# First attention: three and three PSUM banks with exponentials per head, and the small jobs spread over the slots

## The chip, the cores and the metric

The kernel runs on one core of a Trainium2 chip. The metric is the device time of one execution in microseconds; the median of the runs of the kernel before is 375.82 us. Engines are called by their names: TensorE (PE in the rows), VectorE (DVE), ScalarE (ACT), GpSimd (POOL), SyncE (SP), which issues the transfers.

## The reference

Two gated blocks over 8 batches of a 128 x 256 activation. Each block is a cross attention and a feed-forward part, with a layer norm ahead of each and a gate (tanh of a parameter) on each sum. The change is in the attention of the first block; in short:

```
q = Wq @ norm(x) + bq ; k = Wk @ ctx + bk ; v = Wv @ ctx + bv    # 16 heads of 8 channels, 256 positions
dot  = mask * (q . k / sqrt(8)) - (1 - mask) * 1e6
out  = sum_s softmax(dot)[t, s] * mask * v[s]                     # per head
x    = x + tanh(g) * out
```

Behind it come a feed-forward part with quantised activations and weights (256 to 1024 to 256), a causal attention with 16 heads of 16 channels, and a mixture of 8 experts of which 2 count for each token.

## The kernel before, in words

All engines run programs written out by hand, synchronised by semaphores; each engine works strictly in the order of its own code. The first attention is a software pipeline over `LAST + 1 = 12` steps `i`, each of `NP = 8` slots `u`, with one pair of heads in a slot. A batch `b` goes through it like this.

- In step `b` TensorE projects q and k (`project_qk`) into the two halves of PSUM bank 7. ScalarE reads them into `nat` with the biases and makes the high bf16 parts (`evac_qk`); GpSimd and ScalarE make the middle and low parts (`split`, `middle_parts`). SyncE stores the parts to memory (`qk_rows`) and loads them back as stacks `qst` and `kst`, in which each head has 64 rows: q and k in three bf16 parts, the masks, and two rows for the maxima.
- In step `b + 2` TensorE makes the scores of each of the 16 heads (`scores_for_max`, L1079), two matmuls into one bank, in turn in banks 0 and 1, and VectorE takes the row maxima (`row_max`, L738). Scores of head n wait until the reduction of head n - 2 is done.
- In step `b + 3` the maxima are transposed (`turn_maxima`, L1093, slot 1), read out by ScalarE (L535), stored and loaded back into the stack (`store_maxima`, `load_maxima`), all in SyncE's order. In slot 4 TensorE projects v into bank 7 (`project_v`, L1066); ScalarE reads it, GpSimd spreads it into `vz` (`spread_v`).
- `FIRST = 30` slots behind the start, so from slot 6 of step `b + 3`, TensorE makes the scores again, transposed and with the maxima taken off inside the matmul (`scores_less_max`, L1108): four matmuls for a pair of heads, into banks 2 and 3, or 4 and 5. ScalarE takes one exponential of 1024 columns over both banks (`exps`, L528). Two slots later TensorE multiplies with the values into bank 6 (`weigh_values`, L1124, 4 matmuls of float32, which the trace counts as 8).
- In step `b + 5`, slot 2, TensorE swaps the sums of the exponentials to the rows of their outputs, into bank 7 (`swap_sums`, L1139). VectorE takes the reciprocal behind row maximum 6 (`recip_sums`, L754), GpSimd makes the output and adds it to x (`attn_out`), and VectorE takes the statistics for the next norm behind row maximum 12 (`stats_x0`).

Bank 7 is thus used in turn by both projections, the transposed maxima, v and the swapped sums; its users wait for one another by semaphores. Between the reductions VectorE also quantises the feed-forward weights (`quantise_weights`: w1 in step 9, w2 in step 10), and ScalarE sums their magnitudes at the ends of steps 6 and 7 (L503). At the end of step 4 VectorE computes the gates (L843, L846). A step here is named by `i`; step 7 is the one in which the maxima of batch 5 are made. In steps 10 and 11 no scores for maxima are left; VectorE then works on quantised weights and inputs for the feed-forward part, which begins with L858.

## Time and profile before

| | before |
|---|---|
| median of 3 runs | 375.82 us (374.91 to 378.21) |
| profiled execution | 375.47 us, span 373.7 us |
| TensorE, VectorE busy | 80%, 79% of the span |
| ScalarE, GpSimd busy | 50%, 32% |

The profile is that of one execution. Its page gives busy time by engine and by group of instructions; the trace behind it gives the same for any stretch, what each engine waited for, and the instructions in order of time. "L738" is line 738 of the kernel before. In a row in order of time, the number in brackets is the idle time of the engine ahead of the instruction, and what ended it. PEld is TensorE's weight load, which can run beside its matmuls.

### The profile page before, as it was taken

To read this page: it belongs to the slowest core of one execution; us is meant where nothing else is said; L and a number is where in the kernel's file an instruction comes from. 1 tells how busy PE (TensorE), PEld (TensorE's weight loads), DVE (VectorE), ACT (ScalarE), POOL (GpSimd) and SP (SyncE) were. 2 spreads that over 40 slices of the span, in tenths; PEclk is the share of its full clock that TensorE was granted. 3 is DMA by queue.
4 is the path that set the end of the run, shared out by engine and by line. 5 is a ranking of instruction groups with operands and counts; after the bars stand their busy time and mean duration, and the time that the engine had idled before them with its cause. 6 is when DMAs were issued, how large, how long until landed. Compare 5 with 4: busy or idle time off the path is not lost.

```text
span 373.7 us, 5932 instructions
## 1 busy us (share of the span) xinstructions
PE 297.7 (80%) x2072; PEld 148.6 (40%) x2082; DVE 294.5 (79%) x598; ACT 185.6 (50%) x267; POOL 119.6 (32%) x184
## 2 busy tenths in 40 slices
PE   2268799789878887967477767888988799999994
PEld 1122244234333332323245633555446544444441
DVE  1749778777878899798999886889897487888885
ACT  2022266557768556756355445556675233332331
POOL 1822413253566334564438942122220100000000
PEclk9999999699999999999889898999999979999997
DMA  6588483746844000060000020000000000000000
GB/s 178 183 218 248 132 265 124 228 145 177 250 154 113 6 4 2 6 224 3 0 3 0 8 106 1 2 1 3 2 0 2 0 3 0 14 14 14 29 16 29
DMA packets 34886, 27.14 MB, mean 73 GB/s; under 512 B 2936, under 2 KB 34184, under 8 KB 34600
## 3 DMA queue, kind: packets, MB, share of 16 engines
q1 hardware_dynamic: 34856, 26.75, 23.2%
q8 instruction: 17, 0.28, 0.3%
q14 instruction: 13, 0.11, 0.1%
HBM read 19.27 MB, written 8.20 MB: 73 GB/s over the span
## 4 chain that ended last, share of the span: by engine, by line
PE 41%; DVE 34%; DMA 8%; issue 7%; ACT 5%; SPq 2%; POOL 2%; ACTq 0%; DVEq 0%; POOLq 0%
PE PS L1328 15%; DVE m L738 8%; PE PS L1079 5%; DVE recip_z L754 4%; DVE m L906 3%; PE PS L1124 3%; DVE qst L907 3%; PE PS L1246 3%; DMA maxima<-mrows 2%; PE PS L1275 2%; DVE amax L864 2%; DVE wide L858 2%; PE PS L1108 2%; PE PS L1371 2%; PE PS L1139 2%
## 5 line engine op out<-in xcount | busy, mean ns | idle before, releaser
L738 DVE TENSOR_REDUCE m<-PS 128x2 f32<-128x512 f32 x128 | 82.5, 684 | 25.9 <-PE PS L1079 24.3
L528 ACT ACTIVATE wide<-PS 128x1024 f32<-128x1024 f32 x64 | 64.4, 1019 | 26.9 <-PE PS L1108 26.7
L1079 PE MATMUL PS<-kst,qst 64*128 64x256 bf16 x256 | 53.4, 311 | 17.9 <-DVE m L738 16.2
L1124 PE MATMUL PS<-wide,vz 128*32 128x256 f32 x512 | 41.8, 399 | 4.3 <-ACT wide L528 2.2
L690 ACT ACTIVATE hr<-hr 128x512 f32<-128x512 f32 x32 | 20.2, 630 | 41.0 <-DVE hr L972 41.0
L1079 PEld LDWEIGHTS PS<-kst,qst 64*128 64x128 bf16 x256 | 16.5, 99 | 55.8 <-DVE m L738 44.5
L1328 PE MATMUL PS<-w1f,xt 128*128 128x512 f32 x64 | 34.5, 623 | 0.0
L1328 PE MATMUL PS<-w2f,xt 128*128 128x512 f32 x64 | 33.6, 607 | 0.0
L1108 PE MATMUL PS<-qst,kst 64*128 64x256 bf16 x256 | 31.7, 283 | 2.1 <-DMA qst<-maxima 2.1
L972 DVE TENSOR_TENSOR hr<-PS,wide 128x512 f32<-128x512 f32 x32 | 22.1, 690 | 9.8 <-PE PS L1328 8.6
L1016 DVE SCALAR_TENSOR_TENSOR acc<-hr,gates,acc 128x256 f32<-128x256 f32 x56 | 26.9, 481 | 1.2
L644 ACT ACTIVATE qst<-qst 128x1024 f32<-128x1024 f32 x16 | 16.9, 1054 | 20.2 <-DVE qst L907 20.2
L906 DVE TENSOR_REDUCE m<-PS 128x8 f32<-128x1024 f32 x16 | 19.5, 1220 | 8.2 <-PE PS L1246 8.2
L391 POOL TENSOR_TENSOR rest<-nat,parts 128x512 f32<-128x512 f32 x8 | 9.3, 1162 | 43.4 <-ACT parts L516 42.4
L1275 PE MATMUL PS<-ident,qst 128*128 128x128 f32 x128 | 17.2, 278 | 5.7 <-ACT wide L651 5.4
L1049 PE MATMUL PS<-xn,wq 128*128 128x256 f32 x16 | 8.2, 605 | 15.3 <-DVE xn L721 9.0
L907 DVE TENSOR_TENSOR qst<-PS,m 128x1024 f32<-128x1024 f32 x16 | 19.6, 1225 | 0.5
L382 POOL TENSOR_SCALAR var_eps<-mv 128x1 f32<-128x1 f32 x32 | 7.7, 240 | 37.0 <-DVE mv L718 36.6
L651 ACT ACTIVATE wide<-PS 128x1024 f32<-128x1024 f32 x16 | 16.4, 1026 | 6.2 <-PE PS L1275 6.2
L1328 PEld LDWEIGHTS PS<-w2f,xt 128*128 128x128 f32 x64 | 12.6, 197 | 16.3 <-issue 16.3
L383 POOL TENSOR_TENSOR rstd<-var_eps,power 128x1 f32<-128x1 f32 x32 | 18.2, 569 | 2.7
L1246 PE MATMUL PS<-kst,nat 64*128 64x512 f32 x64 | 19.0, 673 | 0.0
(142 smaller groups left out, 537.5 us busy)
## 6 DMA issues: line engine op xcount, KB each, us to landing
qst<-qk_rows SPq DMA_DIRECT2D x8, 512.0 KB, 4.1
kst<-qk_rows SPq DMA_DIRECT2D x8, 512.0 KB, 5.5
qk_rows<-parts SPq DMA_DIRECT2D x8, 384.0 KB, 2.7
qk_rows<-parts SPq DMA_DIRECT2D x8, 256.0 KB, 3.1
qk_rows<-parts SPq DMA_DIRECT2D x8, 128.0 KB, 3.0
gate_mask<-in_mask_rows SPq DMA_DIRECT2D x1, 1024.0 KB, 9.0
w1f<-in_w_t SPq DMA_DIRECT2D x1, 1024.0 KB, 7.6
w2f<-in_w_t SPq DMA_DIRECT2D x1, 1024.0 KB, 7.8
```

The costliest lines, as they stand in the source:

```text
L528: act.activation(prob[:, u % 4, :], PS[:, bank:bank + 2, :].rearrange("p a f -> p (a f)"), ACT.Exp, scale=SCALE0).then_inc(S["prob_ready"], 1)
L738: dve.tensor_reduce(m32[:, :, e, pr], PS[:, e, :].rearrange("p (w s) -> p w s", w=2), AX.X, ALU.max, negate=True).then_inc(S["s_max"], 1)
L906: link(dve.tensor_reduce(m1[:, b % 2, hf, :], s, AX.X, ALU.max))
L907: dve.tensor_tensor(dif[:, b % 2, hf * NH2:(hf + 1) * NH2, :], s, m1[:, b % 2, hf, :].unsqueeze(2).broadcast_to([P, NH2, P]), ALU.subtract)\
L972: dve.tensor_tensor(hb[:, n % 2, :], PS[:, n % 4, :], eb[:, 512 * c:512 * (c + 1)], ALU.add)\
L1016: dve.scalar_tensor_tensor(out=acc[:, b % 2, :], in0=h, scalar=g, in1=acc[:, b % 2, :], op0=ALU.mult, op1=ALU.add).then_inc(S["e_acc"], 1)
L1079: mm = pe.matmul(PS[:, e, tt * F:(tt + 1) * F], qst[head, z, pr, tt * P:(tt + 1) * P], kst[head, z, pr, :], start=True, stop=True)
L1108: mm = pe.matmul(PS[:, 2 + 2 * (u % 2) + e, st * F:(st + 1) * F], kst[head, z, pr, st * P:(st + 1) * P], qst[head, z, pr, :], start=True, ...
L1124: mm = pe.matmul(PS[32 * j:32 * j + 32, 6, what * F:(what + 1) * F], w[:, c0:c0 + 32], p, start=(g == 0), stop=(g == 7), skip_group_check= ...
L1246: mm = pe.matmul(PS[:, 2 * hf + q, :], qt[rows, b % 2, hf, :], kz[rows, b % 2, hf, :, :].rearrange("p v s -> p (v s)"), start=False, stop= ...
L1275: mm = pe.transpose(PS[:, 4 + h // 4, (h % 4) * P:(h % 4 + 1) * P], dif[:, b % 2, hf * NH2 + h, :], ident[:, :])
L1328: mm = pe.matmul(PS[:, q, :], xt[:, b, c, :], ew[c][:, 2 * q:2 * q + 2, :].rearrange("p e d -> p (e d)"), start=(c == 0), stop=(c == FC - 1))
```

## The change

Three kinds of edit in the first attention. Rings: the scores for the maxima use three single banks (0 to 2) in turn, and the scores less the maxima three single banks (3 to 5), one head in each; the exponential is taken per head. Both counters, `t_ps` and `prob_ready`, count heads instead of pairs. Places: from step 3 on the key projection is one slot behind the query projection and waits until ScalarE has read the query projection; the maxima go from slot 1 to 2, v from slot 4 to 3, the swap from slot 2 to 5, the reciprocal from place 6 to 12, the statistics from place 12 to place 2 of the next step. Waits and orders: GpSimd spreads v ahead of the output, and a new semaphore `o_gated` frees the tile `ozs` before the reciprocal is there.

```diff
+    RING = 3
-        V_PLACE, MAXIMA_PLACE, Z_PLACE = 4, 1, 2
-        RECIP_AT = 6
+        K_PLACE, MAXIMA_PLACE, V_PLACE, Z_PLACE = 1, 2, 3, 5
+        RECIP_AT = 12
+        APART = 2
+
+        def k_place(i):
+            return K_PLACE if i > APART else 0
...
-                link(pool.tensor_tensor(attn[:, :], ozs[:, F:2 * F], gate_odd[:, b, :], ALU.mult))
+                pool.tensor_tensor(attn[:, :], ozs[:, F:2 * F], gate_odd[:, b, :], ALU.mult).then_inc(S["o_gated"], 1)
+                pool.wait_ge(S["o_gated"], b + 1)
...
+                if 3 <= i < NB + 3:
+                    spread_v(i - 3)
                 if 5 <= i < NB + 5:
                     attn_out(i - 5)
-                if 3 <= i < NB + 3:
-                    spread_v(i - 3)
...
-            def evac_qk(b):
-                act.wait_ge(S["qk_ps"], b + 1)
-                if b:
-                    act.wait_ge(S["split_ready"], b)
+            def evac_q(b):
+                act.wait_ge(S["q_ps"], b + 1)
+                if b <= APART:
+                    act.wait_ge(S["k_ps"], b + 1)
+                if b:
+                    act.wait_ge(S["rest_ready"], b)
                 act.activation(nat[:, 0:F], PS[:, 7, 0:F], ACT.Identity, bias=bq[:, 0:1]).then_inc(S["nat_ready"], 1)
+
+            def evac_k(b):
+                act.wait_ge(S["k_ps"], b + 1)
...
             def exps(b, u):
-                n = NP * b + u
-                act.wait_ge(S["t_ps"], n + 1)
-                if n >= 4:
-                    act.wait_ge(S["o_ps"], n // 2 * 2 - 2)
-                bank = 2 + 2 * (u % 2)
-                act.activation(prob[:, u % 4, :], PS[:, bank:bank + 2, :].rearrange("p a f -> p (a f)"),
-                               ACT.Exp, scale=SCALE0).then_inc(S["prob_ready"], 1)
+                pairs = NP * b + u
+                if pairs >= 4:
+                    act.wait_ge(S["o_ps"], pairs // 2 * 2 - 2)
+                for e in range(2):
+                    n = 2 * pairs + e
+                    act.wait_ge(S["t_ps"], n + 1)
+                    act.activation(prob[:, u % 4, 2 * F * e:2 * F * (e + 1)], PS[:, RING + n % RING, :],
+                                   ACT.Exp, scale=SCALE0).then_inc(S["prob_ready"], 1)
...
-                    act.wait_ge(S["o_scaled"], b)
+                    act.wait_ge(S["o_gated"], b)
+                    act.wait_ge(S["z_ps"], b)
...
-                    if k == 12 and 5 <= i < NB + 4:
-                        stats_x0(i - 5)
+                    if k == 2 and 6 <= i <= LAST:
+                        stats_x0(i - 6)
+                    if k == 12 and i == LAST:
+                        stats_x0(NB - 2)
...
+            def project_k(b):
                 if b == 1:
                     pe.wait_ge(S["ld_ctx2"], 16)
-                if b:
-                    pe.wait_ge(S["nat_ready"], 2 * b)
-                if b >= 4:
+                if b > APART:
+                    pe.wait_ge(S["nat_ready"], 2 * b + 1)
                     pe.wait_ge(S["v_evac"], b - 3)
...
-                if n >= 2:
-                    pe.wait_ge(S["s_max"], n - 1)
+                if n >= RING:
+                    pe.wait_ge(S["s_max"], n - RING + 1)
...
-            def scores_less_max(b, u):
-
-                n = NP * b + u
-                if u == 0:
+            def scores_less_max(b, u, e):
+
+                n = 2 * (NP * b + u) + e
+                if u == 0 and e == 0:
                     pe.wait_ge(S["m_stacked"], 32 * (b + 1))
-                if n >= 2:
-                    pe.wait_ge(S["prob_ready"], n - 1)
+                if n >= RING:
+                    pe.wait_ge(S["prob_ready"], n - RING + 1)
...
-                        project_qk(i)
+                        project_q(i)
+                    if u == k_place(i) and i < NB:
+                        project_k(i)
                     at = pair_at(i, u, FIRST)
                     if at:
-                        scores_less_max(*at)
+                        scores_less_max(*at, 0)
                     if 2 <= i < NB + 2:
                         scores_for_max(i - 2, 2 * u)
+                    if at:
+                        scores_less_max(*at, 1)
```

On TensorE a step with projections began like this before: both projections (L1049, L1050), a pair's scores less maxima (L1108), scores for a maximum (L1079), value product (L1124), the next head's scores, and in slot 1 the maxima's transpose (L1093).

```order
L1049 MATMUL PS<-xn,wq 128x256
L1050 MATMUL PS<-cs,wk 128x256
L1108 MATMUL PS<-qst,kst 128x256 x4
L1079 MATMUL PS<-kst,qst 128x256 x2
L1124 MATMUL PS<-wide,vz 32x256 x4
L1079 MATMUL PS<-kst,qst 128x256 x2
L1108 MATMUL PS<-qst,kst 128x256 x4
L1079 MATMUL PS<-kst,qst 128x256 x2
L1124 MATMUL PS<-wide,vz 32x256 x4
L1079 MATMUL PS<-kst,qst 128x256 x2
L1093 MATMUL PS<-ident_b,mparts 32x128 x2
```

Now the same place reads as follows; L1064 and L1072 are the projections, L1130 the scores less maxima, L1101 the scores for a maximum, L1146 the value product.

```order
L1064 MATMUL PS<-xn,wq 128x256
L1130 MATMUL PS<-qst,kst 128x256 x2
L1101 MATMUL PS<-kst,qst 128x256 x2
L1130 MATMUL PS<-qst,kst 128x256 x2
L1146 MATMUL PS<-wide,vz 32x256 x4
L1101 MATMUL PS<-kst,qst 128x256 x2
L1072 MATMUL PS<-cs,wk 128x256
L1130 MATMUL PS<-qst,kst 128x256 x2
L1101 MATMUL PS<-kst,qst 128x256 x2
```

The key projection has moved behind the first slot, and the scores less maxima of a pair stand on both sides of the scores for a maximum.

On VectorE, the stretch behind the last maxima (step 10) was before: the maxima's parts, the reciprocal, three passes over the second weights, and the first input norm.

```order
L745 CAST mparts<-m 128x2x16
L747 TENSOR_TENSOR mparts<-m,mparts 128x2x16
L754 RECIPROCAL recip_z<-PS 128x256
L773 TENSOR_SCALAR w2f<-w2f,wscale 128x2048
L775 TENSOR_SCALAR w2f<-w2f 128x2048
L777 TENSOR_SCALAR w2q<-w2f 128x2048
L721 TENSOR_SCALAR xn<-xs,mv,rstd 128x256
```

Now it is this, with the lines of the changed kernel.

```order
L760 CAST mparts<-m 128x2x16
L762 TENSOR_TENSOR mparts<-m,mparts 128x2x16
L732 BN_STATS stats<-xs 128x6
L733 BN_AGGR mv<-stats 128x2
L788 TENSOR_SCALAR w2f<-w2f,wscale 128x2048
L790 TENSOR_SCALAR w2f<-w2f 128x2048
L792 TENSOR_SCALAR w2q<-w2f 128x2048
```

The statistics of batch 4 have come here, and the reciprocal has gone behind the weights and the first quantised input.


## Rows read from the trace of the kernel before

**Rows 1.** The page's head and its first part: busy time, share, instructions.

```profile
span 373.7 us, 5932 instructions
...
PE 297.7 (80%) x2072; PEld 148.6 (40%) x2082; DVE 294.5 (79%) x598; ACT 185.6 (50%) x267; POOL 119.6 (32%) x184
```

**Rows 2.** Stretches: length, busy PE, PEld, DVE, ACT, POOL, granted clock, DMA share, GB/s.

```profile
68.05:86.25 18.20, 16.01 (x132) 6.91 (x136) 13.08 (x23) 8.79 (x12) 7.72 (x10) 0.81 0.74 220
86.25:102.00 15.75, 13.94 (x147) 6.46 (x150) 12.70 (x21) 12.32 (x16) 8.53 (x12) 1.00 0.64 196
102.00:118.30 16.30, 14.02 (x152) 6.20 (x152) 13.17 (x21) 12.87 (x18) 10.76 (x17) 1.00 0.57 171
118.30:134.75 16.45, 13.68 (x141) 6.18 (x140) 14.10 (x24) 10.66 (x16) 6.33 (x11) 1.00 0.01 3
134.75:151.90 17.15, 13.15 (x142) 5.71 (x142) 16.76 (x24) 9.53 (x12) 6.90 (x11) 1.00 0.02 4
151.90:180.20 28.30, 20.16 (x199) 8.08 (x196) 23.55 (x60) 16.69 (x23) 14.02 (x18) 1.00 0.24 76
```

**Rows 3.** Waits between 36 and 150 us: total, times, longest.

```profile
PEld PS L1079 <- DVE m L738: 35.9, 51, 2.4
...
DVE m L738 <- PE PS L1079: 19.6, 35, 2.0
```

**Rows 4.** VectorE in order of time, step 7: start, us, instruction, idle before it.

```profile
102.92 1.89 DVE L738 TENSOR_REDUCE m<-PS 128x2 f32<-128x512 f32 x3 [0.20 <-PE PS L1079]
...
106.66 0.69 DVE L738 TENSOR_REDUCE m<-PS 128x2 f32<-128x512 f32 x1 [0.98 <-PE PS L1079]
108.26 0.69 DVE L738 TENSOR_REDUCE m<-PS 128x2 f32<-128x512 f32 x1 [0.91 <-PE PS L1079]
108.86 1.75 DVE L754 RECIPROCAL recip_z<-PS 128x256 f32<-128x256 f32 x1
```

**Rows 5.** TensorE in order of time: two value products with a slot between.

```profile
96.53 0.64 PE L1124 MATMUL PS<-wide,vz 128*32 128x256 f32 x8
...
97.71 0.64 PE L1124 MATMUL PS<-wide,vz 128*32 128x256 f32 x8
```

**Rows 6.** ScalarE in order of time, start of step 7.

```profile
100.40 1.90 ACT L503 ACTIVATE hr<-w1f 128x2048 f32<-128x2048 f32 x1
...
102.29 1.01 ACT L528 ACTIVATE wide<-PS 128x1024 f32<-128x1024 f32 x1
103.19 0.47 ACT L510 ACTIVATE nat<-PS,bq 128x256 f32<-128x256 f32 x1
103.55 0.48 ACT L511 ACTIVATE nat<-PS,bk 128x256 f32<-128x256 f32 x1
```

**Rows 7.** Groups by line and shape: the copy of 512 columns.

```profile
L549 ACT ACTIVATE ozs<-PS 128x512 f32<-128x512 f32 x8 | 4.8, 594 | 0.0
```

**Rows 8.** VectorE and TensorE in order of time behind step 9.

```profile
154.28 1.76 DVE L754 RECIPROCAL recip_z<-PS 128x256 f32<-128x256 f32 x1 [2.40 <-PE PS L1139]
...
153.11 1.13 PE L1139 MATMUL PS<-ozs,swap_z 128*128 128x256 f32 x4
...
156.27 0.71 PE L1066 MATMUL PS<-wv,cs 128*128 128x128 f32 x4
...
162.46 0.64 PE L1124 MATMUL PS<-wide,vz 128*32 128x256 f32 x8 [2.17 <-POOL vz L412]
```

**Rows 9.** Busy time by stretch, and TensorE in order of time, around 68 us.

```profile
66.00:69.00 3.00, 0.90 (x12) 0.42 (x8) 2.96 (x5) 2.74 (x5) 1.06 (x1) 1.00 0.39 109
69.00:72.00 3.00, 3.00 (x20) 0.88 (x18) 1.68 (x3) 0.66 (x2) 0.17 (x1) 0.51 1.17 308
...
68.82 0.44 PE L1079 MATMUL PS<-kst,qst 64*128 64x256 bf16 x2 [2.10 <-DVE m L738]
```

**Rows 10.** The chain that ended last, in order of time, around 55 us.

```profile
55.30 4.21 DMA maxima<-mrows
...
59.82 1.47 DMA qst<-maxima
```

63 lines of the change are left out of this document (35 added, 28 removed).

## Prediction

> **What bounds the kernel now.** I read the first part of the page, then the busy time by step, then the waits between 36 and 150 us, then the instructions of one step in order. The span is 373.7 us; over it TensorE is busy for 297.7 us and VectorE for 294.5 [rows 1]. The change touches only the first attention, so only its stretch matters. A step begins where VectorE starts the maxima of a new batch, and takes 16 such reductions (L738): 18.20, 15.75, 16.30, 16.45 and 17.15 us for the steps 5 to 9, then 28.30 us until the feed-forward part begins [rows 2].
>
> In step 6 VectorE is busy for 12.70 of 15.75 us and TensorE for 13.94, in step 7 for 13.17 and 14.02 of 16.30 [rows 2]. Neither is full: they wait for each other. TensorE's weight loads waited 35.9 us in 51 places for a reduction, and the reductions 19.6 us in 35 places for scores [rows 3]. This is what two banks make: scores of head n need the reduction of head n-2 finished, and everything behind them in TensorE's order waits too. Step 9 differs: VectorE is busy for 16.76 of 17.15 us there [rows 2], because the weights are quantised in it. Looser coupling can't shorten that step.
>
> The largest holes of VectorE in step 7 are 0.98 and 0.91 us [rows 4], and each follows a crowd elsewhere. Ahead of the first, ScalarE has the weight sum, an exponential and both evacuations one behind the other [rows 6], then the high parts and the next exponentials, and TensorE waits for one of these. The second is the sum swap, which takes TensorE 1.13 us at once (its like: [rows 8]). Right behind it the reciprocal holds VectorE for 1.75 us [rows 4], while only two tiles of scores can be made ready.
>
> **The ring of maxima scores, two banks to three.** No instruction is added. Free-running reductions start 0.60 us apart (three in 1.89 us, one is 0.69) [rows 4], and an unhindered slot of TensorE, two heads, takes 1.18 us from one value product to the next [rows 5]. So the two are matched, at 1.20 against 1.18, and a step loses time only to extras. A third tile puts up to 0.60 us more work before VectorE in each of them.
>
> **The ring of exponential scores, two pairs of banks to three single banks.** This is four heads before and three after. The 64 exponentials of 1024 columns become 128 of 512. By start-to-start times one of 1024 takes 0.90 us (102.29 to 103.19) and one of 256 columns 0.36 (103.19 to 103.55) [rows 6], so 256 columns cost 0.18 and one of 512 should take 0.54: a pair 1.08 instead of 0.90, 1.4 us in a step of eight pairs. No exponential of 512 columns from PSUM stands in the trace; the nearest row is the copy of that shape, 594 ns alone [rows 7], and 0.54 behind another is within it. Bounds for a pair are 0.90 (nothing lost) and 1.19 (two copies with no overlap). ScalarE's 12.32 us of step 6 become 13.7, below the 15.75 [rows 2], so its cover is its own idle time; against a step of 14.2 it is nearly gone. TensorE's order stays as good: scores of heads on rows 0 to 63 and on rows 64 to 127 alternate as before, and eight matmuls of 256 columns fit between two value products [rows 5].
>
> **The small jobs, one per slot.** Placing a step from these durations, with TensorE's start of the query projection as 0, I get the ends of slots 0 to 7 at 1.8, 4.3, 5.8, 8.0, 9.2, 11.8, 13.0 and 14.2 us. Eight slots are 9.4; two projections are the swap's size, 1.1; swap 1.1; value projection 0.7 [rows 8]; transposes 0.2. That is 12.5. The rest is two waits. The key projection now waits until ScalarE has read the query projection, behind two exponentials: the projection's slot would have it at 1.8 and gets it at 2.55, 0.8 us. Behind it on TensorE stand the scores of slot 1 and all after. In slot 3 the second half of the exponential scores waits 0.3 us for the head three before, since ScalarE has the key evacuation, high parts and maxima in those slots. VectorE's 13 us fit into 14.2, the reciprocal at place 12 included, because three tiles stand ready behind it. GpSimd's new order (value spread, then output) has its gated sum ready 0.6 us before ScalarE needs the tile again.
>
> **Step by step.** Step 6: 15.75 to 14.2, 1.5 saved. Step 7: ScalarE starts it 1.9 us late, because it first sums the first weights (1.90 us) [rows 6]; before, the projections were already made by then, now the key projection stands behind it, and the step becomes 15.7: 0.6 saved. Step 8 has no projections; its late start costs nothing more by slot 3, and VectorE's scale work fits: 14.3, I take 14.85, so 1.6 saved. Step 9 is VectorE's: 0.
>
> Step 5 lasts 18.20 us, 2.2 more than the mean of steps 6 and 7, since TensorE runs it in part at its low level. It was busy for 0.90 of 3.00 us, standing 2.10 us behind the gates that VectorE computes, and then ran at a granted 0.51, so 1.2 GHz, in a stretch that it fills [rows 9]; by step 5's mean grant of 0.81 [rows 2] this held for 0.19 x 18.2 / 0.5 = 6.9 us. After the change one more score tile, its exponential scores and a value product go into that hole and it is cut in two by the key projection's wait; the longer half is then about 0.8 us. I take it that the clock stays up: 18.2 to 14.2, 4.0 saved.
>
> Against it stands the start. In steps 3 and 4 the first exponential scores of a batch wait for a transfer chain: 4.21 us until the maxima are written [rows 10], and another 1.5 us back. The maxima's transpose sits one slot later, 1.2 us, and what the third bank and the single projection save ahead of it is mostly eaten in the wait; I put step 5's start 0.6 us later.
>
> The tail: after step 9 VectorE stands 2.40 us for the swap at 151.9 to 154.3, and TensorE 2.17 us for the value spread [rows 8]. With the reciprocal behind the weights, and the spread ahead of the output on GpSimd, both holes close, but the statistics of batch 4 come into this stretch (0.6 us) and the next reciprocal may come up to 0.6 us early for its sum, as exponentials are slower there. Bounds are 0 and 2.4 saved; I take 1.2.
>
> **Sum.** 4.0 - 0.6 + 1.5 + 0.6 + 1.6 + 0 + 1.2 = 8.3 us. The profiled execution took 375.47 us around its 373.7 of span, 0.35 under the median 375.82 of the runs shown. 375.47 - 8.3 = **367.2 us**. The feed-forward part and all behind it start earlier and keep their length.
>
> **The rivals.**
> *The clock falls again* (in step 5, or elsewhere once). For it: an idle hole stays at the same place, and three banks in turn still leave small holes. Against it: the hole is shorter. It costs the 2.2 us above: 369.4; two such stretches 371.6. The Trainium skill, "TensorE: Matmul & The Clock Gate", section "A second HAM failure mode: psum-queue depth-cycling", says that cycling through PSUM banks with micro-idles between matmul groups makes the clock go back and forth between its levels. By that rule, the worst case is this rival; the trace agrees only in part, as the steps 6 to 9 have the same small holes and are granted 1.00.
>
> *ScalarE becomes the bound.* 13.7 us is my figure for it; with 1.19 for a pair it is 14.6, and the key projection's and maxima's waits grow with it. The gains of steps 6 to 8 halve (1.8 lost) and the tail's goes, since two steps of it run at the pace of exponentials (1.2 lost), and step 5's shrinks by 1: 371.2.
>
> *VectorE's floor is reached.* All waits above vanish into the third bank; steps 5 to 8 take about 13.2, VectorE's busy time in step 7: a further 1.0 in three of them and 1.6 in step 8: 362.6.
>
> *Slower: three heads are too few.* In each slot the second half of the scores needs the exponential of the first half of the slot before. If ScalarE lags by one slot in general, TensorE waits there, between the maxima scores and the value product, and VectorE starves. At 0.4 us in 30 of the 56 slots of steps 3 to 9 it costs 12 us: 379.2. It decides from 0.15 us in each of the 56 slots, 8.4 us. Against it: value products of every second slot already need the pair just before, and ScalarE is idle for 3.4 us of steps 6 and 7 each [rows 2].
>
> **How the numbers follow.** Forecast 0.50; clock falls 0.20; ScalarE bound 0.12; VectorE's floor 0.08; three heads too few 0.07; nothing that counts (gains eaten by waits that I don't see) 0.03. A difference under 1% is about what a measurement of this kernel can't tell from none; that is 372.1 to 379.6 us. Forecast, clock and floor lie below it, and of the ScalarE rival most: 0.84 faster, 0.10 same, 0.06 slower. The range must hold 8 in 10: from the floor's 362.5 to 372.5, where the ScalarE rival and two low stretches end.
>
> **What would show it.** Right: steps 6 and 8 at 14 to 15 us between the first reductions, step 9 at 17; the reductions' wait for scores between 36 and 150 us down from 19.6 to below 10 us; no granted 0.5 around 69 us; no hole of over 1 us on VectorE behind step 9; exponentials about 0.61 us each and 0.54 apart. Wrong: a wait of TensorE on exponentials in most slots; the key projection waiting over 1.5 us in steps 5 and 6; a low stretch of the clock inside steps 5 to 9; the transfer of the maxima ending over 1 us later than now in steps 3 and 4.

## The result, and the profile of the changed kernel

The changed kernel takes 365.72 us (median of 4 executions, 361.58 to 373.48) against 375.99 of the kernel before on the same chip. The ratio is 0.962, 95% interval 0.954 to 0.969; ratios, here and below, leave out executions in the chip's slower state, and medians do not. On two other chips the ratio was 0.978 (0.971 to 0.985) and 0.975 (0.967 to 0.983). So it is faster on all three, by 8.8 to 10.5 us of the medians, though on the two other chips the interval does not exclude a gain of under 2%. The two executions behind the first ratio, 361.58 and 362.22 us, lie under my 367.2 and just under my range.

Four executions of the changed kernel were profiled, and two more of the kernel before. The first one is the slowest of all, 373.48 us. I read it beside the third (362.85 us), in which TensorE's clock does not fall before 170 us. The pages' heads, first the slowest, then the third:

```profile
span 371.7 us, 6016 instructions
PE 302.3 (81%) x2082; PEld 148.8 (40%) x2082; DVE 290.7 (78%) x598; ACT 190.4 (51%) x331; POOL 121.1 (33%) x184
```

```profile
span 361.0 us, 6016 instructions
PE 291.0 (81%) x2082; PEld 144.3 (40%) x2082; DVE 290.4 (80%) x598; ACT 190.5 (53%) x331; POOL 120.8 (33%) x184
```

Against [rows 1] VectorE has 4 us less of busy time although no instruction was taken from it, and ScalarE only 5 more. The busy time of the third execution in the steps 5 to 9 and behind them (columns as in [rows 2]):

```profile
69.83:84.25 14.42, 12.36 (x130) 5.38 (x126) 12.25 (x21) 10.80 (x22) 7.75 (x10) 1.00 0.65 205
84.25:99.08 14.83, 13.94 (x142) 6.33 (x142) 12.60 (x22) 12.13 (x24) 8.56 (x12) 1.00 0.68 204
99.08:114.80 15.72, 13.36 (x144) 6.01 (x144) 12.60 (x21) 13.02 (x26) 8.55 (x12) 1.00 0.65 191
114.80:129.29 14.49, 13.05 (x146) 5.96 (x150) 12.88 (x24) 10.95 (x23) 6.30 (x10) 1.00 0.24 65
129.29:145.50 16.21, 14.32 (x158) 5.48 (x152) 16.07 (x26) 11.90 (x24) 8.06 (x10) 1.00 0.02 4
145.50:171.58 26.08, 19.68 (x182) 8.04 (x178) 23.72 (x60) 16.11 (x32) 16.32 (x22) 0.98 0.27 82
```

and the fourth of these stretches, step 8, in the slowest execution:

```profile
114.28:134.66 20.38, 18.95 (x146) 7.67 (x150) 13.20 (x24) 10.95 (x23) 6.28 (x10) 0.67 0.17 47
```

Step 8 is 5.9 us longer there, at a mean grant of 0.67; VectorE and ScalarE do the same work in both. The waits of the third execution, 36 to 143 us, to be held against [rows 3]:

```profile
DVE m L753 <- PE PS L1101: 17.8, 28, 2.5
PEld PS L1101 <- DVE m L753: 17.2, 36, 1.2
```

The wait of TensorE's weight loads for reductions has halved (35.9 to 17.2 us). The reductions' wait for scores went only from 19.6 to 17.8, where I wanted under 10. From step 5 to the end of step 9 it fell from 13.0 to 8.3 us in the same view; 9.5 of the 17.8 now lie ahead of step 5.

All profiled executions by step. Each column is the distance between the first reductions of two steps; step 9 ends with its last reduction, the tail is from there to the feed-forward part, the rest is from there to the end. Worked out from the instructions in order of time:

| | 2 | 3 | 4 | 5 | 6 | 7 | 8 | 9 | tail | rest |
|---|---|---|---|---|---|---|---|---|---|---|
| before, first | 12.90 | 15.50 | 15.97 | 18.22 | 15.74 | 16.30 | 16.44 | 16.27 | 29.14 | 193.5 |
| before, second | 14.15 | 15.91 | 16.00 | 17.81 | 15.73 | 16.31 | 17.96 | 16.27 | 29.13 | 193.6 |
| before, third | 14.13 | 15.80 | 16.10 | 17.91 | 15.73 | 16.31 | 18.78 | 19.29 | 29.11 | 195.2 |
| changed, first | 12.83 | 14.33 | 18.10 | 14.14 | 15.28 | 15.72 | 20.38 | 15.30 | 27.00 | 194.7 |
| second | 13.79 | 14.05 | 17.57 | 14.11 | 14.82 | 15.72 | 21.43 | 15.29 | 27.00 | 189.6 |
| third | 13.22 | 14.47 | 18.13 | 14.42 | 14.83 | 15.72 | 14.49 | 15.30 | 26.99 | 189.5 |
| fourth | 14.04 | 14.13 | 17.66 | 13.87 | 14.83 | 15.72 | 14.49 | 15.29 | 26.99 | 189.4 |

Step 7 repeats to 0.01 us, the tail to 0.03; steps 8 and 9 and the rest differ within one kernel, by the clock.

### The profile page after: what moved, and what is told of

Its sections match the earlier page's. It is cut to its first block, busy times and chain, and to the rows that moved or that the text cites. A ratio compares the mean times of both kernels' runs of the same rounds, so it can differ in the third digit from the quotient of the medians.

```text
span 371.7 us, 6016 instructions
## 1 busy us (share of the span) xinstructions
PE 302.3 (81%) x2082; PEld 148.8 (40%) x2082; DVE 290.7 (78%) x598; ACT 190.4 (51%) x331; POOL 121.1 (33%) x184
## 4 chain that ended last, share of the span: by engine, by line
PE 42%; DVE 29%; DMA 8%; ACT 7%; issue 7%; SPq 4%; POOL 2%; ACTq 0%; DVEq 0%; POOLq 0%
PE PS L1356 16%; DVE m L753 5%; PE PS L1101 4%; PE PS L1146 3%; DVE m L923 3%; DMA maxima<-mrows 3%; DVE qst L924 3%; PE PS L1130 3%; PE PS L1274 2%; DVE recip_z L769 2%; PE PS L1303 2%; DVE amax L881 2%; DVE wide L875 2%; ACT wide L540 2%; SPq L267 2%
## 5 line engine op out<-in xcount | busy, mean ns | idle before, releaser
L753 DVE TENSOR_REDUCE m<-PS 128x2 f32<-128x512 f32 x128 | 81.0, 683 | 29.7 <-PE PS L1101 29.3
L540 ACT ACTIVATE wide<-PS 128x512 f32<-128x512 f32 x128 | 68.8, 597 | 28.7 <-PE PS L1130 28.1
L1101 PE MATMUL PS<-kst,qst 64*128 64x256 bf16 x256 | 52.8, 321 | 9.0 <-DVE m L753 4.6
L1146 PE MATMUL PS<-wide,vz 128*32 128x256 f32 x512 | 44.1, 419 | 1.8 <-ACT ozs L562 1.5
L1130 PE MATMUL PS<-qst,kst 64*128 64x256 bf16 x256 | 36.7, 292 | 3.4 <-DMA qst<-maxima 3.0
L1101 PEld LDWEIGHTS PS<-kst,qst 64*128 64x128 bf16 x256 | 18.8, 102 | 45.5 <-DVE m L753 27.2
L1356 PE MATMUL PS<-w1f,xt 128*128 128x512 f32 x64 | 35.5, 638 | 0.0
L387 POOL TENSOR_SCALAR var_eps<-mv 128x1 f32<-128x1 f32 x32 | 8.9, 277 | 41.5 <-DVE mv L733 41.1
L1303 PE MATMUL PS<-ident,qst 128*128 128x128 f32 x128 | 17.8, 285 | 4.8 <-ACT wide L666 4.6
L1064 PE MATMUL PS<-xn,wq 128*128 128x256 f32 x16 | 8.1, 600 | 16.4 <-DVE xn L736 8.8
L388 POOL TENSOR_TENSOR rstd<-var_eps,power 128x1 f32<-128x1 f32 x32 | 20.1, 627 | 2.7
L924 DVE TENSOR_TENSOR qst<-PS,m 128x1024 f32<-128x1024 f32 x16 | 19.6, 1224 | 0.5
L1130 PEld LDWEIGHTS PS<-qst,kst 64*128 64x128 bf16 x256 | 13.0, 97 | 16.2 <-issue 6.8
L666 ACT ACTIVATE wide<-PS 128x1024 f32<-128x1024 f32 x16 | 16.4, 1027 | 5.9 <-PE PS L1303 5.9
```

Source lines behind the costliest of these rows:

```text
L540: act.activation(prob[:, u % 4, 2 * F * e:2 * F * (e + 1)], PS[:, RING + n % RING, :], ACT.Exp, scale=SCALE0).then_inc(S["prob_ready"], 1)
L753: dve.tensor_reduce(m32[:, :, e, pr], PS[:, n % RING, :].rearrange("p (w s) -> p w s", w=2), AX.X, ALU.max, negate=True).then_inc(S["s_max ...
L924: dve.tensor_tensor(dif[:, b % 2, hf * NH2:(hf + 1) * NH2, :], s, m1[:, b % 2, hf, :].unsqueeze(2).broadcast_to([P, NH2, P]), ALU.subtract)\
L1101: mm = pe.matmul(PS[:, n % RING, tt * F:(tt + 1) * F], qst[head, z, pr, tt * P:(tt + 1) * P], kst[head, z, pr, :], start=True, stop=True)
L1130: mm = pe.matmul(PS[:, RING + n % RING, st * F:(st + 1) * F], kst[head, z, pr, st * P:(st + 1) * P], qst[head, z, pr, :], start=True, stop ...
L1146: mm = pe.matmul(PS[32 * j:32 * j + 32, 6, what * F:(what + 1) * F], w[:, c0:c0 + 32], p, start=(g == 0), stop=(g == 7), skip_group_check= ...
```

## The experiments

Medians are of 6 executions, and of 11 or 13 of the kernel before beside them, unless said otherwise.

**The two further profiles of each kernel** settle what belongs to a kernel and what to an execution.

> The changed kernel once more, unaltered. The profiled execution of it took 373.48 us and had a low stretch of TensorE's clock from 115 to 129 us, in step 8, while others took 361.6 and 362.2 us. Theory A (the rings and places work as forecast, and what spreads the times is where the clock is low): this one lies near 362 us when no low stretch falls between 60 and 150 us, with steps 5 to 8 at 14 to 15.7 us. Theory B (the extra gain over my 367.2 us comes from the parts behind the first attention): steps 5 to 9 as forecast, and the stretch from the feed-forward part on shorter than before's 193.5 us.

> The changed kernel, unaltered, on the chip of the other three: the measure for them. Theory: 362 to 373 us as before, median 365 to 366, with step 4 at 17.5 to 18.1 us and either a step 8 of 14 to 14.9 us with no low stretch of TensorE's clock in it, or one of 20 to 21.5 with it. Rival: the low stretch in step 8 belongs to every execution; then it shows again, and the median's 10 us under the kernel before would hold in spite of it.

> The changed kernel, unaltered, for a fourth profile. Theory: step 4 again at 17.5 to 18.1 us, step 6 at 14.8 to 15.3, step 7 at 15.7, the tail at 27.0, which were the same in all three so far; step 8 at 14.5 or 20.4 to 21.4, as the low stretch comes or not.

> The kernel before, unaltered, for a second profile. Theory: the low stretch in step 5 (step of 18.2 us, 1.8 to 2.4 over the mean of its neighbours) and the two late stretches (77.6 and 77.2 us against 76.0 and 75.0 in other executions) are matters of the single execution: at least one of the two further executions has a step 5 of 16 us or a late part of 76.0 or 75.0 us. Rival: all three come again each time; then they belong to the kernel, and the change took them away.

> The kernel before, unaltered, for a third profile; the same two theories as for the second.

Measured: the changed kernel 365.91 us (ratio 0.978), 365.11 (ratio 0.975) and a single 362.01; the kernel before 378.47 and 384.32, each once. The table has the profiles. The low stretch in step 5 came in all three executions of the kernel before, and in none of the four of the changed one. The low stretch in step 8 came in two of four of the changed kernel, and in the same step (from 123 us) in two of three of the kernel before. The rest took 193.5 us or more in all three of before, and 189.4 to 189.6 in three of four of the changed kernel. So the rival of the last two expectations held for the low stretch in step 5 and, in these three, for the length of the rest.

**Rings or places.** First the kernel before with `RING = 3`, both sets of banks and the exponentials per head, but all small jobs where they were. Then the changed kernel with the old two and two pairs of banks. Then the changed kernel with its six banks split otherwise. (The last two keep the wait of the query projection for the values' evacuation.)

> The kernel before with three and three banks and an exponential per head, all small jobs at their old places. Theory A (loose coupling is what counts, places share in it): steps 6 to 8 about 15 us instead of 16.2, no gain in the tail, so about 371 us; VectorE's holes at the sum swap shrink from 0.9 to 0.3 us. Rival (the crowded slots are the cause, the banks matter little): within 1% of before, 375 us. Rival (three heads for the exponentials are too few): over 377 us with waits of TensorE for exponentials.

> The changed kernel with the old rings: two banks for the maxima scores, two pairs of banks and one exponential per pair. Theory A: steps 6 to 8 about 15.3 us, since the sum swap and the reciprocal still find only two tiles ready, but the tail behind step 9 shorter by 1 to 2 us: about 371 us. Rival (places are all of it): 362 to 364 us. Rival (the places hurt without the third bank, by the key projection's new wait): 375 us or more.

```diff
-    RING = 3
+    RING_S, RING_T = 2, 4    # two banks for the maxima, four for the exponentials
```

> The changed kernel with two banks for the maxima scores and four single banks for the exponential scores, still one exponential per head. Against places_only it prices the smaller exponentials, against the changed kernel the third maxima bank. Theory A: the third maxima bank is worth 4 to 6 us, so about 367 us here and above the changed kernel; exponentials per head cost nothing or gain a little, since each starts as soon as its head's scores are there. Rival (three heads of exponential scores hold TensorE up): this one is as fast as the changed kernel or faster, 362 us or less.

Rings alone 371.69 us against 374.74, ratio 0.994 (0.987 to 1.000), an interval that reaches 1. Places alone 376.44, ratio 1.009 (1.004 to 1.015): about 1% slower. Two and four 373.86, ratio 1.002 (0.996 to 1.007), where I had about 367. The changed kernel on the same chip had 0.978. By these ratios the parts are about -2 and +3 us apart and -8 together, and with two banks for the maxima the same places are worth nothing in the total.

The steps show less of a puzzle. Steps 6 and 7 had the full grant in all of these profiled executions; the last column is the wait of TensorE's weight loads for reductions, 36 to 150 us:

| | step 6 | step 7 | both, against before | wait |
|---|---|---|---|---|
| before | 15.74 | 16.30 | | 35.9 |
| rings alone | 15.08 | 16.15 | -0.81 | 20.1 |
| places alone | 15.73 | 15.91 | -0.40 | 29.7 |
| two and four | 15.84 | 15.98 | -0.22 | 33.5 |
| changed, third | 14.83 | 15.72 | -1.49 | 17.2 |

Here each part helps alone, and the two together bring 0.28 us more than their sum. The third bank of the maxima is worth 1.27 us in the two steps (two and four against the changed kernel) and takes most of the wait away. What turns the totals around lies elsewhere. Step 4 took 18.54 us with the places alone and 18.90 with two and four. And both profiled executions have a low stretch of 17.1 us in step 9, which took 21.6 us for the changed kernel's 15.3. The mean grant of the executions behind the ratios was 0.949 for places alone and 0.970 for the kernel before beside them, about 15 us more at the low level; at 5.9 us for the 13.7 of low stretch in step 8 above, I estimate 6 to 7 us for that. So how much of the totals is coupling, and how much is where the clock was low, these runs do not separate. Two other expectations missed: with the rings alone the hole at the sum swap stayed at 0.91 us, where I had 0.3, and with the places alone the tail shortened by 0.5 us (28.61), where I had 1 to 2.

The row of the wait with two and four:

```profile
PEld PS L1103 <- DVE m L753: 33.5, 55, 1.7
```

**Which places.** The changed kernel with the key projection, maxima and values where they were; only the swap, the reciprocal, the statistics and GpSimd's order stay as changed.

```diff
-        K_PLACE, MAXIMA_PLACE, V_PLACE, Z_PLACE = 1, 2, 3, 5
+        K_PLACE, MAXIMA_PLACE, V_PLACE, Z_PLACE = 1, 1, 4, 5
-        APART = 2
+        APART = 7
```

> The changed kernel with the key projection beside the query projection, the maxima in slot 1 and the values in slot 4, so as before; the rings, the swap in slot 5, the reciprocal at place 12, the statistics in the next step and GpSimd's order stay as changed. The rings alone took about 3 us off, rings and all places 9 to 10. Theory: of the places it is the swap's and the reciprocal's that count (1.1 us of TensorE and 1.75 of VectorE, one behind the other in slots 2 and 3 before, beside the maxima and the projections); then this comes within 2 us of the changed kernel: 364 to 368. Rival: the even spread over all slots counts, and each piece pays a part; then it lies half way, 369 to 371. The steps behind step 9 (27.0 us against 29.1 from the last reduction to the feed-forward part) are expected at 27.0, since they hang on the swap's side.

367.19 us against 375.63, ratio 0.983 (0.978 to 0.989); the changed kernel beside it 365.11. This lies in the band of the first theory, but the ratio is 0.009 above the changed kernel's 0.975, about 3 us, and not within 2. Against the rings alone (0.994, on another chip) it is some 4 us better. So of what the places add to the rings more than half comes with the swap, the reciprocal, the statistics and GpSimd's order, which were not parted, and the rest with the other places. Its tail took 27.61 us, where 27.0 was expected. Its step 7 took 15.19 us, less than the changed kernel's 15.72, its step 8 16.10 with one short low stretch.

**GpSimd's order.** The output of a batch ahead of the spread of the values again, all else as changed.

```diff
+                if 5 <= i < NB + 5:
+                    attn_out(i - 5)
                 if 3 <= i < NB + 3:
                     spread_v(i - 3)
-                if 5 <= i < NB + 5:
-                    attn_out(i - 5)
```

> The changed kernel with GpSimd's two jobs in the order of the kernel before: the output of batch i - 5 ahead of the spread of the values of batch i - 3. Theory: with the reciprocal at place 12, in slot 6, the spread then ends behind it, later than the slot in which the first value product wants it (slot 0 of the next step); TensorE waits for the spread at every step, by 0.5 to 1.5 us in 6 or 7 steps: 5 us slower than the changed kernel, 370 to 372. The order of the two is then not an extra but what makes the reciprocal's place possible. Rival: the spread still ends in time, as the gated products of the output are ready early; within 1 us of the changed kernel.

391.59 us, ratio 1.045 (1.036 to 1.054): not 5 but 26 us slower than the changed kernel. GpSimd and TensorE in order of time, one step:

```profile
119.23 0.73 POOL L430 TENSOR_TENSOR attn<-attn,recip_z 128x256 f32<-128x256 f32 x1 [2.47 <-DVE recip_z L769]
120.04 0.73 POOL L432 TENSOR_TENSOR xs<-xs,attn 128x256 f32<-128x256 f32 x1
120.72 0.73 POOL L408 TENSOR_TENSOR vsb<-vsb,bv 128x256 f32<-128x256 f32 x1
121.54 1.24 POOL L417 TENSOR_SCALAR vz<-vsb,src_mask 128x128 f32<-128x128 f32 x2
```

```profile
122.88 1.08 PE L1146 MATMUL PS<-wide,vz 128*32 128x256 f32 x8 [2.70 <-ACT wide L540]
```

GpSimd stands 2.47 us for the reciprocal with the spread behind it; the spread ends at 122.78, and the value product starts at 122.88 after 2.70 us idle (the wait is put down to ScalarE, but GpSimd's end is what it follows by 0.1 us). Steps 6 to 9 take 17.8 to 19.6 us, the tail 37.6 for 27.0, and TensorE, idle in each step, is granted its low level again and again (mean 0.929 over the span). The order to which I gave no term of its own is what the reciprocal's place stands on.

**The key projection and the start.** `APART = 7` puts both projections side by side in all steps; `start_as_before` puts the key projection beside the query's and the maxima in slot 1 up to step 4.

> The changed kernel with both projections in slot 0 in all steps, evacuations too. Theory A (the key projection's wait for ScalarE costs 0.8 us a step, and 1.2 in step 7): without it steps 6 and 7 get shorter by 0.5 to 1 us unless ScalarE's crowd at the step's start comes back, which costs as much; so the same within 1%, 364 to 368 us. Rival (the split is a main part of the gain): 369 us or more.

> The changed kernel with steps 3 and 4 as before: the key projection beside the query projection up to step 4, and the maxima's transpose in slot 1 there. Step 4 took 18.1 and 17.6 us in the profiles of the changed kernel, against 15.97 before. Theory A (the transfer chain of the maxima starts one slot later while TensorE is still at its low level, and the scores wait for its end): the first reduction of step 5 comes 1.5 to 2.5 us earlier, at about 67 us, and the time falls by as much, to about 364 us. Rival (later steps take it up): the reduction comes earlier but the end does not.

Key beside query: 369.13 us, scattered from 362.16 to 376.0, ratio 0.978 (0.971 to 0.986); its step 4 took 15.38 us, step 7 15.65, step 8 14.49. Start as before: 367.90, ratio 0.983 (0.978 to 0.987); step 4 took 16.83. So the split of the projections costs about 2 us in step 4, of which 1 comes back in step 3 (15.39 us with both side by side, 14.25 in the changed kernel), and from step 5 on it neither costs nor gains: the wait for ScalarE that I had priced made no step longer by more than 0.1 us. The spread of these times is too wide to say whether the total is lower without it. Start as before did not reach the 364 us of its theory; its step 5 began at 68.1 us, where about 67 was expected and the changed kernel has 69.1 to 69.8. The maxima's place counts too, but not as I had it: with both projections side by side, steps 3 and 4 together took 31.4 to 31.5 us in the three kernels with the maxima in slot 1, and 30.6 and 30.8 in the two with them in slot 2.

What step 4 is made of shows on TensorE. Value products of eight matmuls in order of time, in the third execution of the changed kernel:

```profile
51.59 1.08 PE L1146 MATMUL PS<-wide,vz 128*32 128x256 f32 x8
...
55.25 1.08 PE L1146 MATMUL PS<-wide,vz 128*32 128x256 f32 x8
...
57.23 0.92 PE L1146 MATMUL PS<-wide,vz 128*32 128x256 f32 x8
```

and in the kernel before:

```profile
51.99 0.64 PE L1124 MATMUL PS<-wide,vz 128*32 128x256 f32 x8
```

1.08 us is the product at 1.2 GHz and 0.64 at 2.4: in the kernel with GpSimd's old order, the product of 1.08 us shown above stands in a stretch that the clock column grants 0.5. TensorE reached its upper level at 52.0 us before, when step 4 began, and at 57.9 us in the changed kernel, 6 us into it. (The column says 1.00 for both, since it knows nothing ahead of the first change; the times are those of its first record.) Five executions that are alike up to step 5 line up by how much of step 4 ran at the low level:

| low part of step 4 | 4.9 | 5.1 | 6.1 | 6.2 | 7.8 |
|---|---|---|---|---|---|
| step 4 | 17.57 | 17.66 | 18.10 | 18.13 | 18.80 |

The first four are the changed kernel, the last the one with the sums moved, below. That is 0.42 us for each us of low level, so that by 1.4 us, as in key beside query, I estimate 16.1: most of the lost time is the late rise. All eight profiled executions with the split start have 4.9 to 7.8 us of it, the ten others 2.8 or less. So the late rise goes with the split. A longer stand of TensorE is not what makes it: ahead of the first batch's scores less maxima it stood 2.58 us in the changed kernel and 1.58 before, but 2.99 in start as before, which had the upper level from 50.4 us. Here are the changed kernel, the kernel before and start as before:

```profile
47.12 0.62 PE L1130 MATMUL PS<-qst,kst 64*128 64x256 bf16 x4 [2.58 <-DMA qst<-maxima]
```

```profile
46.08 0.61 PE L1108 MATMUL PS<-qst,kst 64*128 64x256 bf16 x4 [1.58 <-DMA qst<-maxima]
```

```profile
46.37 0.61 PE L1133 MATMUL PS<-qst,kst 64*128 64x256 bf16 x4 [2.99 <-DMA qst<-maxima]
```

**The sums of the weights.** Both sums of magnitudes stood at the ends of steps 6 and 7, where the second is followed by the low stretch of step 8. Here they stand behind slot 5; a second kernel has this and the start as before, a third this and the key beside the query.

```diff
-                if i == 6:
-                    sum_magnitudes(0, w1f)
-                if i == 7:
-                    sum_magnitudes(1, w2f)
+                    if i in (6, 7) and u == 5:
+                        sum_magnitudes(i - 6, (w1f, w2f)[i - 6])
```

> The changed kernel with ScalarE's two sums of weight magnitudes moved from the ends of steps 6 and 7 to behind slot 5 of these steps, where the sum swap gives ScalarE idle time. In three profiled executions of the changed kernel the clock fell at 115 us, right behind the second sum. Theory A (the holes that ScalarE's late start makes are what brings the clock down in step 8, and they cost step 7 its key projection): step 7 near 14.5 us instead of 15.7, step 8 near 15 instead of 20 or 21 in the profile, and a median of 360 to 362 us against the changed kernel's 366. Rival (the hole behind VectorE's reciprocal alone brings the clock down): step 7 shorter, step 8 still 20 us, 364 to 366 us. Rival (any ScalarE delay only moves): no change.

> Both sums_inside and start_as_before in the changed kernel. Theory A: their gains add, 358 to 360 us. Rival (both only move where the clock is low): no better than the better of the two.

> The changed kernel with both sums of magnitudes behind slot 5 of steps 6 and 7, and the key projection beside the query projection in all steps (the split never happens). My theory: the split costs about 2 us in step 4 (17.6 to 18.1 us against 15.38 without it) and nothing else depends on it, and the second sum at the end of step 7 is what lets TensorE fall to 1.2 GHz in step 8 (20.4 or 21.4 us against 14.0). Then both edits together take 6 + 2 us off the changed kernel's runs that had the low stretch: median 359 to 362, step 8 at 14.0 to 14.5, step 4 at 15.4 to 15.6. Rival: where the low stretch falls is set by chance from run to run, so that the median lies at 362 to 370 as without the moved sums, with a spread of over 8 us. Second rival: with the sum inside steps 6 and 7 and the key projection at once behind it, ScalarE is late there and steps 6 and 7 grow by over 0.5 us each.

(The first of these texts speaks of three profiled executions of the changed kernel. There were two by then, with falls at 115.2 and 114.7 us; rings alone had one at 115.6.)

365.24 us (ratio 0.975, 0.970 to 0.980), 362.79 (0.968, 0.963 to 0.973) and 362.82 (0.972, 0.965 to 0.979). All three medians miss their bands of 360 to 362, 358 to 360 and 359 to 362. The third has step 4 at 15.71 and step 8 at 13.99, as expected; its step 6 is 0.5 us longer than the changed kernel's (15.33) and its step 7 0.4 shorter (15.32). None of the three profiled executions has a low stretch in step 8, against two of four of the changed kernel; but key beside query and start as before, in which the sums stand as in the changed kernel, have none either, so this does not show that the sums bring it. The first one's median is the changed kernel's within 1 us. The other two are about 2.5 us under it, the best seen here; the intervals overlap.

What precedes the fall in step 8, at 115.2 us, is two holes on TensorE. The changed kernel's first execution by stretches of 3 us (columns as in [rows 2]), and TensorE's instructions at the two holes:

```profile
112.00:115.00 3.00, 1.87 (x24) 0.71 (x26) 2.83 (x8) 3.00 (x6) 1.47 (x2) 1.00 0.50 137
115.00:118.00 3.00, 3.00 (x23) 1.35 (x26) 2.32 (x6) 1.65 (x5) 0.79 (x2) 0.53 0.83 213
```

```profile
112.69 0.27 PE L1101 MATMUL PS<-kst,qst 64*128 64x256 bf16 x1 [1.07 <-DVE m L753]
...
114.64 0.39 PE L1130 MATMUL PS<-qst,kst 64*128 64x256 bf16 x2 [0.43 <-ACT wide L540]
```

The first hole is the reciprocal at place 12, the second ScalarE's sum. The third execution has the same two holes, 1.07 and 0.44 us, and the clock stays up:

```profile
111.00:114.00 3.00, 1.93 (x30) 0.58 (x24) 3.00 (x4) 2.94 (x5) 2.67 (x4) 1.00 0.38 111
114.00:117.00 3.00, 2.56 (x29) 1.23 (x26) 2.83 (x7) 2.75 (x7) 0.20 (x1) 1.00 1.02 282
```

So the holes are at the place of the fall but do not decide it. Why the clock falls in one execution and not in the next was not found.

**VectorE beside GpSimd.** The kernel before with one edit: the passes over the second weights go behind the quantised inputs of step 10.

```diff
-                    if i == 10 and k in (7, 8, 9):
-                        quantise_weights(1, w2f, w2q, "w2_done", k - 7)
+                    if i == 10 and k in (13, 14, 15):
+                        quantise_weights(1, w2f, w2q, "w2_done", k - 13)
```

> The kernel before with one edit: the three passes over the second weights in step 10 stand behind the quantised inputs and the statistics (places 13 to 15) instead of ahead of them (7 to 9), away from GpSimd's output of batch 5. Theory (the two engines slow each other): the second and third pass take 1.16 to 1.26 us instead of 1.63, GpSimd's three additions and products beside them 0.72 to 0.77 instead of 1.55, 1.59 and 1.70, and the stretch from the last reduction to the feed-forward part shortens by up to 1 us, if no other GpSimd work meets them there. Rival: the durations are those of the passes themselves (the second of w2 has 2048 columns at 1.63 in any place); then nothing changes in them.

VectorE and then GpSimd in order of time, kernel before:

```profile
155.96 1.19 DVE L773 TENSOR_SCALAR w2f<-w2f,wscale 128x2048 f32<-128x2048 f32 x1
157.18 1.63 DVE L775 TENSOR_SCALAR w2f<-w2f 128x2048 f32<-128x2048 f32 x1
158.85 1.63 DVE L777 TENSOR_SCALAR w2q<-w2f 128x2048 bf16<-128x2048 f32 x1
```

```profile
156.19 1.55 POOL L424 TENSOR_TENSOR attn<-attn,recip_z 128x256 f32<-128x256 f32 x1 [3.71 <-DVE recip_z L754]
157.81 1.59 POOL L426 TENSOR_TENSOR xs<-xs,attn 128x256 f32<-128x256 f32 x1
159.36 1.70 POOL L403 TENSOR_TENSOR vsb<-vsb,bv 128x256 f32<-128x256 f32 x1
```

and with the passes moved:

```profile
165.24 1.23 DVE L775 TENSOR_SCALAR w2f<-w2f 128x2048 f32<-128x2048 f32 x1
166.50 1.23 DVE L777 TENSOR_SCALAR w2q<-w2f 128x2048 bf16<-128x2048 f32 x1
```

```profile
159.53 0.73 POOL L424 TENSOR_TENSOR attn<-attn,recip_z 128x256 f32<-128x256 f32 x1 [3.71 <-DVE recip_z L754]
160.34 0.72 POOL L426 TENSOR_TENSOR xs<-xs,attn 128x256 f32<-128x256 f32 x1
161.03 0.77 POOL L403 TENSOR_TENSOR vsb<-vsb,bv 128x256 f32<-128x256 f32 x1
...
165.37 2.40 POOL L383 TENSOR_TENSOR rstd<-var_eps,power 128x1 f32<-128x1 f32 x1
```

The same instructions take 1.23 instead of 1.63 us and 0.72 to 0.77 instead of 1.55 to 1.70, and the tail shortens from 29.14 to 28.26 us. The median of 11 executions is 371.17 us against 374.33, ratio 0.990 (0.985 to 0.995), more than the 0.9 us of the tail; the difference is not accounted for. The rival, that the passes are this long anywhere, falls. The new places meet GpSimd too: there its small power (L383), elsewhere 0.57 us, takes 2.40 and VectorE loses nothing.

In these rows the one that starts second is the one that gets longer, by the profile's spans. GpSimd's product of 156.19 us starts inside the pass of 155.96: it takes 1.55 us, and the pass 1.19. The passes of 157.18 and 158.85 start while GpSimd is at work and take 1.63; the small power of 165.37 starts inside the pass of 165.24 and takes 2.40, and the pass 1.23.

The profiled execution had no low stretch in step 5 and took 15.26 us for it, a stretch that the edit does not touch.

## Why the prediction was right and wrong

Its sum is held against the third execution, 362.85 us, 12.6 under the 375.47 that it started from. A plus is time lost.

| step of the prediction | forecast | measured |
|---|---|---|
| start of step 5 | +0.6 | +1.75 (68.08 to 69.83) |
| step 5 | -4.0 | -3.8 |
| step 6 | -1.5 | -0.9 |
| step 7 | -0.6 | -0.6 |
| step 8 | -1.6 | -1.95 |
| step 9 and tail | -1.2 | -3.1 |
| feed-forward part and behind | 0 | -4.0 |
| sum | -8.3 | -12.6 |

**Up to the feed-forward part the sum held, 8.3 forecast and 8.6 measured**, but from errors that cancel, and in a pair of executions of which the second has no low stretch there. The feed-forward part began at 180.2, 183.1 and 187.3 us in the three executions of the kernel before, and at 177.0, 177.7, 171.5 and 170.8 in the four of the changed one.

- *Step 5*: 18.2 to 14.4, forecast 14.2. The clock stayed up in all four executions. The part that is the clock's is larger than my 2.2: the kernel with the weight passes moved shows the old step without the low stretch at 15.26, so 2.6 to 3.0 were the clock's, and 0.8 the schedule's (1.1 over the four executions), where I had 2.2 and 1.8.
- *Step 6*: three of four at 14.83, one at 15.28, for 14.2. The hand placement was short in two ways: its named terms, 12.5 and the two waits of 0.8 and 0.3, add up to 13.6 and not to its 14.2, and the step took 0.6 more than the 14.2. The key projection's wait was 0.49 us there and not 0.8, so it is not the missing term; which one is stays open. *Step 7*: 15.72 for 15.7. The key projection waited 1.25 us for ScalarE, which was late by its sum. But with key beside query, which has no such wait, the step took 15.65, so the wait is not what keeps it long, and the hit is in part luck. The row of the wait:

```profile
100.29 0.70 PE L1072 MATMUL PS<-cs,wk 128*128 128x256 f32 x2 [1.25 <-ACT nat L518]
```

- *Step 8*: 14.49 where the clock held, for 14.85.
- *The exponentials* came as sized one by one. Their group in the third execution, and ScalarE in order of time:

```profile
L540 ACT ACTIVATE wide<-PS 128x512 f32<-128x512 f32 x128 | 68.9, 597 | 25.9 <-PE PS L1130 25.1
```

```profile
103.43 1.07 ACT L540 ACTIVATE wide<-PS 128x512 f32<-128x512 f32 x2
...
106.40 2.24 ACT L540 ACTIVATE wide<-PS 128x512 f32<-128x512 f32 x4
```

  One is 597 ns. Two take 1.07 us, so they start 0.47 apart; four take 2.24, (2.24 - 0.60) / 3 = 0.55 apart. I had 0.54. But ScalarE is busy for 12.13 us of step 6, where I had 13.7. Over the whole attention the exponentials are busy for 68.9 us against 64.4 before, 0.07 us more for a pair and not 0.18, since one of 1024 columns, which mostly stood alone, was busy for 1.02:

```profile
L528 ACT ACTIVATE wide<-PS 128x1024 f32<-128x1024 f32 x64 | 64.4, 1019 | 26.9 <-PE PS L1108 26.7
```

- *The start*: step 3 gained 1.5 us (15.74 to 14.25, means of three and four executions), as the third bank lets it, and step 4 lost 1.85 (16.02 to 17.87). I had put the loss down to the slot of the maxima. What my sum lacked is TensorE's level, which rises 5 to 6 us into step 4 where the projections are split. One sign that I had named for being wrong came, against the execution that I priced: the scores behind the first transfer of the maxima start at 47.12 us for 46.08. The other two executions of the kernel before have 47.90 and 48.08. Averaged over the executions step 5 begins at 69.4 before and 69.5 after, so the loss of 1.75 is in part the early start of that one execution of before.

**The term that was mis-sized: step 9 and the tail**, 1.2 us forecast out of 0 to 2.4, 3.1 measured. I wrote "Step 9 is VectorE's: 0" and took VectorE's 16.76 us of busy time as fixed. It was not: the second pass over the first weights took 1.70 us in step 9 before, where it starts inside an addition of GpSimd, and 1.26 in the changed kernel; the two passes of [rows 8]'s stretch went from 1.63 to 1.23. That is 0.44 + 0.80 = 1.24 us of the missing 1.9; the rest is not resolved. First the kernel before, VectorE and GpSimd, then the changed kernel:

```profile
143.50 1.70 DVE L775 TENSOR_SCALAR w1f<-w1f 128x2048 f32<-128x2048 f32 x1
```

```profile
143.39 0.72 POOL L426 TENSOR_TENSOR xs<-xs,attn 128x256 f32<-128x256 f32 x1
```

```profile
136.40 1.26 DVE L790 TENSOR_SCALAR w1f<-w1f 128x2048 f32<-128x2048 f32 x1
...
146.79 1.23 DVE L790 TENSOR_SCALAR w2f<-w2f 128x2048 f32<-128x2048 f32 x1
148.05 1.23 DVE L792 TENSOR_SCALAR w2q<-w2f 128x2048 bf16<-128x2048 f32 x1
```

The Trainium skill, "GPSIMD Engine Reference", section "Specifications", has GpSimd's SBUF interfaces shared with VectorE, with contention for some of VectorE's instructions. The traces agree (1.63 against 1.23 us, 1.55 against 0.73). The holes of 2.40 and 2.17 us closed as forecast; one of 0.98 us is left on TensorE, and on VectorE one of 1.00, which was there before (1.01).

**The step that failed: "The feed-forward part and all behind it start earlier and keep their length."** Its length was 193.5 us in the execution that I priced, and 189.4 to 189.6 in three of four of the changed kernel. The difference is low stretches of the clock. Lined up instruction by instruction on VectorE, the execution that I priced and the third of the changed kernel keep step within 0.3 us, but for three places: 1.6 us around 229 to 233 us and 1.7 around 298 to 304, where the first is at its low level and the other is not, and 0.5 at the end. Two stretches of 10 us from the same part of the experts, the kernel before with 25 records of matmuls and the third execution of the changed one with 33:

```profile
296.50:306.50 10.00, 9.53 (x25) 5.30 (x26) 6.73 (x42) 3.22 (x6) 0.00 (x0) 0.66 0.01 2
```

```profile
286.05:296.05 10.00, 9.53 (x33) 4.99 (x34) 7.95 (x44) 3.77 (x6) 0.00 (x0) 1.00 0.01 2
```

My base of 375.47 us held these stretches, and I took them for part of the work; I had looked at the low stretch in step 5 and at no other. The kernel before does not hold as many of them in every execution. Eight of its executions beside the experiments, whose traces were not kept, had a mean grant of 0.978, where the one that I priced had 0.958, and took 371.92 to 374.04 us. Six of the changed kernel had 0.976 to 0.978 and took 362.01 to 365.60. The means are 372.7 and 364.0, on several chips: at the same grant the change is worth about 9 us, near my sum of 8.3, and what failed is in the main the base. Whether the change makes such stretches rarer is open. Three of three profiles of the kernel before have a rest of 193.5 us or more, and the changed kernel's first has 194.7; of the nine other kernels with changed places, two lie at 189.6 and 189.7, seven at 191.4 to 194.6.

**The rivals.** The clock fell again in step 8, in two executions of four. I gave this 2.2 us and 369.4; it cost 5.9 and 6.9 us, since the stretch lasted 13.7 and 17.1 us where step 5's lasted 6.8. This is the slow end of the changed kernel in the two profiled executions that have it, 373.48 and 369.11 us; for the others it is not shown. The rule of the Trainium skill cited there, that bank cycling with small holes lets the clock go back and forth, agrees as far as one hole of 1.07 us precedes the fall; the third execution had the hole without the fall. ScalarE did not become the bound, and three heads were enough: TensorE waited at most 0.8 us at a time for an exponential. VectorE's floor was not reached; the time of that rival came about in another way. Its sum was also wrong: 13.2 us in steps 5 to 8 is 1.0, 1.0, 2.5 and 1.65 under my 14.2, 14.2, 15.7 and 14.85, so 6.2 us and not 4.6, and 361.0 us. The lower end of my range hung on it; the 361.58 and 362.22 us that fall under 362.5 do not fall under 361.0. That the change needs GpSimd's new order stood nowhere in my sum: without it, it loses 16 us instead of winning 10.

## What to carry to other kernels

Before pricing a change on one profiled execution, look through its whole clock row: each low stretch, also those far from the change, is a term that may come or go. Two parts of a change can look worthless apart and bring 8 us together, and part of that can be the clock: compare them step by step, where the grant is the same, before calling it coupling. In such steps the third buffer and the moved jobs both helped here, and a little more together. And when a wait is moved, look at every job that stands behind the waiting engine, here GpSimd's spread: its order is part of the change.

## What the runs showed of the hardware

- VectorE's passes over 2048 columns and GpSimd's work lengthen each other when they run side by side: passes of 1.23 us took 1.63 to 1.70, additions and products of 0.73 us 1.55 to 1.70, and a GpSimd instruction of 0.57 us 2.40. In the rows shown the one that starts second gets longer; a pass under way lost nothing.
- With the same program, TensorE's low stretch in step 8 came in two executions of four of the changed kernel, 13.7 and 17.1 us long, and cost 5.9 and 6.9 us. At the start, the low part of step 4 cost 0.42 us for each us.
- The column of the granted clock is silent ahead of its first change. The durations tell the level there: a value product of eight matmuls took 1.08 us low, 0.64 high.
